# Copying and storing eight-window laps of an edge matrix whole instead of in two halves

## The chip, the cores and the metric

The kernel runs on one core of one Trainium2 chip. Its time is the device time of that core in microseconds (us). The engines are TensorE (PE in the rows, its weight loads PEld), VectorE (DVE), ScalarE (ACT), GpSimd (POOL) and SyncE (SP), which issues most of the DMAs. ScalarE copies matmul results out of PSUM to SBUF, and DMAs move SBUF data to the chip's memory (HBM). PSUM has 8 banks; the matrices here are built with four banks for each of two buffers.

## What is computed

Four graph layers over 3125 nodes of 128 features and 103,125 edges (sorted by their target), each followed by a layer norm:

```python
edge_index = jnp.stack([src, dst])
x = _layernorm(x + _L0_gnn_ref(x, src, dst, edge_weight, L0_gnn_weight, L0_gnn_b))   # weighted sum over edges
x = _layernorm(x + _L1_gnn_ref(x, edge_index, ...))                                  # attention with 4 heads
x = _layernorm(x + _L2_gnn_ref(x, Wq, Wk, Wv, Wo, edge_index))                       # dot product attention
x = _layernorm(x + _L3_gnn_ref(x, edge_index, ...))                                  # two mean aggregations
```

Every layer gathers rows of `src`, weighs them, and sums them by `dst`. The kernel does no gathers for that: it first builds two dense matrices of 3200 x 3200, the number of edges and the sum of edge weights for every pair of target and source, and then works with matrix products.

## The kernel before

The program runs stages one after the other. `edge_tables` prepares tables of the edges; `build_matrices` makes the dense matrices and writes them to HBM under the name `adjacency`; then come the aggregation of layer 0 (`agg_gcn`), the attention of layer 1, the attention of layer 2, and two aggregations of layer 3. All later stages read `adjacency` or what was made from it, and each stage ends for all engines before the next one starts. The change lies in `build_matrices` alone.

That stage goes in 132 laps (`LAPS`). A lap makes 8 windows (`LW`) of 3 rows of both matrices. Four engines work on it behind each other, and each has a loop written out four laps at a time (`each_lap`). `u` is the parity of the lap, and every buffer exists twice, one for each parity:

- VectorE (`onehots`, L462): waits on `used` until the products of the lap before last are done, then makes the planes `bm_hot` in two instructions, L472 and L476.
- TensorE (`products`, L507): waits on `copied` (L512) until the copies of the lap before last are done, so that its four PSUM banks are free, and on `made` for VectorE. Then it runs 24 products (L518).
- ScalarE (`copy_out`, L547): waits on `used` for the products, and copies the lap's four banks of PSUM to `bm_stage` (L552), in two instructions of two banks each (`HALF_BANKS`). Ahead of each half `h` it waits on `stored[u][h]` until the store of that half from the lap before last has landed.
- SyncE (`store`, L577): after each half copy it issues a store of 96 partitions x 4 windows x 200 values of f32, which is 307,200 bytes (L580), whose landing raises `stored[u][h]` by 16.

In HBM one window of one partition is a run of 800 bytes; the next window of that partition is 96 such runs further on.

After the laps each engine waits for what is outstanding, and a second pass (`redo`) goes over windows that hold too many edges for one product.

Of the kernel before, what the change touches and what calls it, by code (L numbers as in the profile page):

```python
# [18 lines left out]
ACT = mybir.ActivationFunctionType  # L19
# [29 lines left out]
KEYS = WD * HI  # L49
LW = 8  # L50
LAPS = 4 * (NP // (4 * WD * LW))
# [354 lines left out]
def build_matrices(nc, k):  # L406


    with ExitStack() as ctx:
        def sb(name, shape, dt=F32):  # L410
            return ctx.enter_context(nc.sbuf_tensor(name, shape, dt))

        def sem(name):
            return ctx.enter_context(nc.semaphore(name))
# [4 lines left out]
        stage = sb("bm_stage", [KEYS, 2, LW, 2, SL])  # L419
        ps = ctx.enter_context(nc.psum_tensor("bm_ps", [P, 8, BANK], F32))  # L420
        used, lows, made, copied, redo_step, redo_made, redo_used, redo_copied, redo_stored = map(
            sem, ("bm_used", "bm_lows", "bm_made", "bm_copied", "bm_redo_step", "bm_redo_made", "bm_redo_used",
                  "bm_redo_copied", "bm_redo_stored"))
        stored = [[sem(f"bm_stored{s}{h}") for h in range(2)] for s in range(2)]
        block = ctx.enter_context(nc.Block())
        WHY = "the tables' ranges lie inside the columns"
        BANKS = 4
        PER_BANK = LW // BANKS
        HALF_BANKS = BANKS // 2
        HALF_LW = LW // 2  # L430
        WIDE = 2 * SL
        MOST = LAPS * LW * NCH

        def each_lap(eng, work):

            with eng.Fori(0, LAPS // UNROLL) as some:
                for u in range(UNROLL):
                    work(some * UNROLL + u, u % 2, some * (UNROLL // 2) + u // 2)
# [4 lines left out]
        def each_crowded(eng, work):  # L443

            def inside(w, sizes):
                begin = table(eng, k.before, w, MOST)
                end = table(eng, k.before, w + sizes[0], MOST)
                with eng.If(begin < end):
                    if len(sizes) == 1:
                        work(w, begin, end)  # L450
                    else:
                        with eng.Fori(0, sizes[0] // sizes[1]) as i:
                            inside(eng.snap(i * sizes[1] + w), sizes[1:])
                    table(eng, k.first, w, NCH)

            inside(0, (LAPS * LW, 96, LW, 1))
# [45 lines left out]
        @block.tensor  # L502
        def _(pe):
            pe.sem_inc(used, RING)  # L504
            pe.sem_inc(copied, 4)

            def products(lap, u, nth):  # L507
                def place(i, v):
                    b, c = divmod(i, PER_BANK)
                    return ps[0:SL, BANKS * u + b, c * WIDE + SL * (v > 0):(c + 1) * WIDE]  # L510

                pe.wait_ge(copied, lap * 2 + 2)  # L512
                pe.wait_ge(made, lap + 1)
                for i in range(LW):
                    a, b = divmod(i, 2)
                    for v in range(PARTS):
                        moving = hot[:, u, 1:3, a, :, b] if v == 0 else hot[:, u, 2 + v, a, :, b]
                        last = pe.matmul(place(i, v), hot[:, u, 0, a, :, b], moving, start=i % PER_BANK == 0 and v == 0,  # L518
                                         stop=True, skip_group_check=True)
                last.then_inc(used, 1)  # L520

            def redo(w, begin, end):
                def chunk(at, start):
                    pe.wait_ge(redo_made, at + 1)
                    for v in range(PARTS):
                        last = pe.matmul(ps[0:SL, 0, SL * (v > 0):WIDE], redo_key[:], redo_oh[:, 0:2] if v == 0 else redo_oh[:, 1 + v],
                                         start=start and v == 0, stop=True, skip_group_check=True)
                    last.then_inc(redo_used, 1)

                pe.wait_ge(redo_copied, begin + 1)  # L530
                chunk(begin, True)
                with pe.Fori(begin + 1, end) as at:
                    chunk(at, False)

            each_lap(pe, products)
            pe.wait_ge(copied, 2 * LAPS + 4)
            each_crowded(pe, redo)

        @block.scalar
        def _(act):  # L540
            for s in range(2):
                for h in range(2):
                    act.sem_inc(stored[s][h], 16)
            act.sem_inc(redo_copied, 1)
            act.sem_inc(redo_stored, 16)

            def copy_out(lap, u, nth):  # L547
                act.wait_ge(used, lap + (RING + 1))
                for h in range(2):
                    bank = BANKS * u + HALF_BANKS * h  # L550
                    act.wait_ge(stored[u][h], nth * 16 + 16)
                    act.activation(stage[:, u, HALF_LW * h:HALF_LW * (h + 1)].rearrange("p (b w) v c -> p b (w v c)", b=HALF_BANKS),  # L552
                                   ps[0:KEYS, bank:bank + HALF_BANKS, 0:PER_BANK * WIDE], ACT.Copy).then_inc(copied, 1)

            def redo(w, begin, end):
                act.wait_ge(redo_used, end + 1)
                act.wait_ge(redo_stored, begin * 16 + 16)
                act.activation(stage[:, 0, 0].rearrange("p v c -> p (v c)"), ps[0:KEYS, 0, 0:WIDE], ACT.Copy
                               ).then_inc(redo_copied, 1)
                with act.Fori(begin + 1, end) as at:  # L560
                    act.sem_inc(redo_copied, 1)
                act.wait_ge(redo_copied, end + 1)
                act.dma_start(k.adj_w[:, bass.ds(w, 1), :], stage[:, 0, 0:1].rearrange("p w v c -> p w (v c)")
                              ).then_inc(redo_stored, 16)
                act.wait_ge(redo_stored, begin * 16 + 32)
                with act.Fori(begin + 1, end) as at:
                    act.sem_inc(redo_stored, 16)

            each_lap(act, copy_out)
            for s in range(2):  # L570
                for h in range(2):
                    act.wait_ge(stored[s][h], 16 * (LAPS // 2) + 16)
            each_crowded(act, redo)

        @block.sync
        def _(sp):
            def store(lap, u, nth):  # L577
                for h in range(2):
                    sp.wait_ge(copied, lap * 2 + (5 + h))
                    sp.dma_start(k.adj_w[:, bass.ds(lap * LW + HALF_LW * h, HALF_LW), :],  # L580
                                 stage[:, u, HALF_LW * h:HALF_LW * (h + 1)].rearrange("p w v c -> p w (v c)")
                                 ).then_inc(stored[u][h], 16)

            each_lap(sp, store)
            for s in range(2):
                for h in range(2):
                    sp.wait_ge(stored[s][h], 16 * (LAPS // 2) + 16)


def tile_columns(t, width=D, per_bank=4):  # L590
# [1317 lines left out]
def program(nc, ins, out):  # L1908
# [16 lines left out]
    with ExitStack() as ctx:  # L1925
# [6 lines left out]
        with ExitStack() as edges:  # L1932
            def esb(name, shape, dt=F32):
                return edges.enter_context(nc.sbuf_tensor(name, shape, dt))

            k.chunk_in = [ctx.enter_context(nc.semaphore(f"chunk_in{b}")) for b in range(BATCHES)]
            k.own_in = [ctx.enter_context(nc.semaphore(f"own_in{b}")) for b in range(BATCHES)]
            k.near = esb("near", [P, NWP // LW, 2 + PARTS, LW], BF16)
            k.before = esb("before_row", [1, NWP], I32)
            k.first = esb("first_row", [1, NWP], I32)  # L1940
            k.col_key = esb("col_key", [P, ECOL])
            k.col_low = esb("col_low", [P, ECOL])
            k.col_parts = esb("col_parts", [P, PARTS, ECOL])
            k.key_base = esb("key_base", [P, NWP])
            k.iota_low = esb("iota_low", [P, SL], I16)
            k.low_grid = esb("low_grid", [P, SL, 2], I16)
            edge_tables(nc, k)
            build_matrices(nc, k)
# [51 lines left out]
```

## Time and profile before

| | us |
|---|---|
| median of 3 runs | 2395.16 |
| lowest and highest | 2394.97 and 2396.43 |
| the profiled execution, its own time | 2394.97 |
| its span in the profile | 2393.0 |
| first copy of `build_matrices` starts | 77.94 |
| last copy of `build_matrices` starts | 399.07 |
| first load of the stage after it | 406.86 |

The span is cut into work of the engines by source line. Times inside it count from its start. A group of instructions is shown with its busy time, the mean duration of one, and the idle time of its engine just before its instructions, with what ended it. Issue to landing is the time from a DMA's issue on its queue to the semaphore that says that all of it is written.

### The profile page before, as it was taken

The numbers are of one execution on the slowest core, as the hardware profiler recorded it, in microseconds if no ns is written. First come the engines' busy times: TensorE is split into PE (matmuls) and PEld (weight loads), VectorE is DVE, ScalarE is ACT, GpSimd is POOL, SyncE is SP. The second block draws the span as 40 slices with busy tenths as digits, with TensorE's granted clock in tenths as the row PEclk, the third lists the DMA queues.
The fourth block names the chain that finished last, engine by engine and source line by source line (L and its number), as shares of the span: only waits on it lengthen the run. The fifth ranks groups of instructions, "written<-read, shape, count | busy, mean of one in ns | idle before, by whom it ended". The sixth has DMA issues, their size and how long they took to land. (4 is left out here: it accounts for less than half of the span.)

```text
span 2393.0 us, 43431 instructions
## 1 busy us (share of the span) xinstructions
PE 1886.5 (79%) x16106; PEld 1441.6 (60%) x16107; DVE 1777.8 (74%) x1696; ACT 1180.8 (49%) x2134; POOL 126.1 (5%) x221
## 2 busy tenths in 40 slices
PE   2566665995788988888988888954999998598794
PEld 2566664443566766666766666642788887355452
DVE  5999996003289999999999999754887885671474
ACT  1466664001376777777777776632666664101001
POOL 4000000000100000000000000000000000010120
PEclk9899998998799999999999999976999999799897
DMA  3699898994243124443124442114555540592592
GB/s 105 168 251 250 250 251 234 272 272 96 59 111 96 48 84 112 111 111 99 45 81 112 111 111 85 31 35 89 133 131 115 115 105 3 215 422 85 229 410 74
DMA packets 483112, 341.98 MB, mean 143 GB/s; under 512 B 323112, under 2 KB 475072, under 8 KB 476400
## 3 DMA queue, kind: packets, MB, share of 16 engines
q1 hardware_dynamic: 480688, 338.63, 50.7%
q0 software_dynamic: 720, 1.77, 0.3%
q10 hardware_dynamic: 1648, 0.83, 0.1%
q8 instruction: 37, 0.61, 0.1%
q14 instruction: 19, 0.16, 0.0%
HBM read 214.18 MB, written 127.01 MB: 143 GB/s over the span
## 5 line engine op out<-in xcount | busy, mean ns | idle before, releaser
L1223 ACT ACTIVATE exponentials<-gr_ps,att_cols 128x256 f32<-128x256 f32 (+1 forms) x1300 | 493.2, 492 | 183.9 <-PE gr_ps L1113 182.2
L1113 PE MATMUL gr_ps<-ident,gr_r 128*128 128x128 f32 x2500 | 381.9, 292 | 69.1 <-DVE gr_r L1331 67.1
L1113 PEld LDWEIGHTS gr_ps<-ident,gr_r 128*128 128x128 f32 x2500 | 284.4, 147 | 152.9 <-issue 130.1
L1144 PE MATMUL gr_ps<-exponentials,heads 128*33 128x128 f32 x5000 | 363.5, 277 | 14.1 <-DVE exponentials L1338 14.1
L1338 DVE SCALAR_TENSOR_TENSOR exponentials<-exponentials,gr_count_t 128x3072 f32<-128x3072 f32 (+1 forms) x104 | 348.9, 3354 | 22.6 <-ACT exponentials L1223 18.5
L1304 DVE CUSTOM_DVE_ANT_0 gr_unread<-gr_src_rows,gr_closed 128x3125 bf16<-128x3125 f32 (+1 forms) x100 | 344.1, 3441 | 18.2 <-ACT gr_closed L1216 17.9
L518 PE MATMUL bm_ps<-bm_hot 128*100 128x100 bf16 (+1 forms) x3168 | 222.9, 226 | 120.0 <-DVE bm_hot L476 119.9
L1144 PEld LDWEIGHTS gr_ps<-exponentials,heads 128*33 128x33 f32 x5000 | 254.2, 111 | 80.6 <-issue 56.1
L518 PEld LDWEIGHTS bm_ps<-bm_hot 128*100 128x100 bf16 x3168 | 206.2, 126 | 136.7 <-DVE bm_hot L476 136.7
L552 ACT ACTIVATE bm_stage<-bm_ps 96x800 f32<-96x800 f32 x264 | 205.9, 829 | 138.0 <-PE bm_ps L518 136.8
L814 PE MATMUL sage_ps<-sage_counts,sage_parts 128*128 128x400 bf16 x1200 | 207.7, 337 | 15.2 <-DVE sage_counts L848 15.2
L476 DVE TENSOR_TENSOR bm_hot<-bm_hot,near 128x2400 bf16<-128x2400 bf16 x132 | 185.8, 1408 | 18.9
L1331 DVE TENSOR_SCALAR gr_r<-gr_src_rows,gr_lift_u,gr_floor_u 128x3125 f32<-128x3125 f32 (+1 forms) x100 | 188.0, 1920 | 13.1 <-PE gr_ps L1113 7.5
L814 PEld LDWEIGHTS sage_ps<-sage_counts,sage_parts 128*128 128x128 bf16 x1200 | 118.5, 99 | 104.7 <-DVE sage_counts L848 16.3
L1562 PE MATMUL ar_ps<-KT,ar_left 128*128 128x400 f32 x400 | 146.1, 509 | 15.6 <-DVE ar_low_u L1653 14.0
L1581 PEld LDWEIGHTS ar_ps<-ar_pt,X 128*128 128x128 f32 x1250 | 147.1, 194 | 11.5 <-ACT ar_pt L1625 4.5
L714 PE MATMUL agg_gcn_ps<-agg_gcn_ring,agg_gcn_left 128*128 128x400 f32 x400 | 142.0, 510 | 15.1 <-DMA agg_gcn_ring<-adjacency 15.1
L1581 PE MATMUL ar_ps<-ar_pt,X 128*128 128x128 f32 x1250 | 149.3, 277 | 0.0
L472 DVE TENSOR_TENSOR bm_hot<-low_grid,near 128x1600 bf16<-128x1600 int16 x132 | 130.1, 985 | 1.8 <-PEq L504 0.9
L848 DVE CAST sage_counts<-sage_ring 128x3200 bf16<-128x3200 f32 x50 | 93.7, 1874 | 46.8 <-POOL sage_ring L804 46.8
L726 DVE COPY agg<-agg_gcn_ps 128x1600 f32<-128x1600 f32 x1 | 1.8, 1825 | 169.2 <-PE agg_gcn_ps L714 169.2
L714 PEld LDWEIGHTS agg_gcn_ps<-agg_gcn_ring,agg_gcn_left 128*128 128x128 f32 x400 | 75.0, 192 | 82.2 <-issue 29.5
(307 smaller groups left out, 1897.1 us busy)
## 6 DMA issues: line engine op xcount, KB each, us to landing
sage_ring<-count_by_source SPq DMA_DIRECT2D x50, 1600.0 KB, 9.2
adjacency<-bm_stage SPq DMA_DIRECT2D x264, 300.0 KB, 3.2
agg_gcn_ring<-adjacency SPq DMA_DIRECT2D x25, 1600.0 KB, 15.0
gr_count<-adjacency SPq DMA_DIRECT2D x25, 1600.0 KB, 9.7
ar_counts<-adjacency SPq DMA_DIRECT2D x25, 1600.0 KB, 8.4
count_by_source<-gr_count_t SPq DMA_DIRECT2D x12, 3200.0 KB, 17.2
fg_node<-gat_node_sums SPq DMA_DIRECT2D x1, 1650.0 KB, 6.1
count_by_source<-gr_count_t SPq DMA_DIRECT2D x1, 1600.0 KB, 7.1
```

Of the source, the lines that this page charges most:

```text
L476: dve.tensor_tensor(planes(2, PARTS), low.to_broadcast([P, PARTS, LW * SL]), near(2, PARTS), ALU.mult).then_inc(made, 1)
L518: last = pe.matmul(place(i, v), hot[:, u, 0, a, :, b], moving, start=i % PER_BANK == 0 and v == 0, stop=True, skip_group_check=True)
L552: act.activation(stage[:, u, HALF_LW * h:HALF_LW * (h + 1)].rearrange("p (b w) v c -> p b (w v c)", b=HALF_BANKS), ps[0:KEYS, bank:bank + ...
L714: last = pe.matmul(ps[:, b, 0:CW], left[:, u, :], ring[:, u, b * CW:(b + 1) * CW], start=False, stop=True, skip_group_check=True)
L814: last = pe.matmul(ps[:, b, 0:CW], parts[:, u, i, :], counts[:, u, b * CW:(b + 1) * CW], start=False, stop=True, skip_group_check=True)
L1113: last = pe.transpose(ps[:, i % RINGS, c:c + P], r[:, j, s * P:(s + 1) * P], k.ident[:])
L1144: last = pe.matmul(ps[j * PAIR:j * PAIR + C + 1, 7, 0:P], heads[:, h, s, :], e[:, s, j * P:(j + 1) * P], start=s == 0, stop=s == NT - 1, s ...
L1223: last = act.activation(e[:, s, 0:w], ps[:, i % RINGS, c:c + w], ACT.Exp, bias=cols[:, h, s:s + 1])
L1304: dve.tensor_tensor_reduce(out=unread[:, 0:n], in0=src_rows[:, h, 0:n], in1=closed[:, j, 0:n], scale=1.0, scalar=FLOOR, op0=ALU.subtract, ...
L1331: last = dve.tensor_scalar(r[:, j, 0:n], src_rows[:, h, 0:n], lift_u[:, h, j:j + 1], floor_u[:, h, j:j + 1], ALU.add, ALU.max)
L1338: dve.scalar_tensor_tensor(part, part, 1.0, count_t[:, first:last, 0:w], ALU.min, ALU.mult).then_inc(weighed, 1)
L1581: last = pe.matmul(ps[:, 7, 0:P], k.X[:, first + j, :], pt[:, i, j * P:(j + 1) * P], start=first + j == 0, stop=first + j == NT - 1, skip_ ...
```

## The change

Each lap's four banks are copied by one instruction of ScalarE instead of two, and leave by one store of 614,400 bytes instead of two of 307,200. There is one semaphore for each buffer of `bm_stage` instead of one for each of its halves. The counts of `copied` and `stored` follow from that. The bytes, their order in HBM, the number of buffers, and the instructions of VectorE and TensorE are the same.

```diff
-        stored = [[sem(f"bm_stored{s}{h}") for h in range(2)] for s in range(2)]
+        stored = [sem(f"bm_stored{s}") for s in range(2)]
...
-            pe.sem_inc(copied, 4)
+            pe.sem_inc(copied, 2)
...
-                pe.wait_ge(copied, lap * 2 + 2)
+                pe.wait_ge(copied, lap + 1)
...
             def copy_out(lap, u, nth):
                 act.wait_ge(used, lap + (RING + 1))
-                for h in range(2):
-                    bank = BANKS * u + HALF_BANKS * h
-                    act.wait_ge(stored[u][h], nth * 16 + 16)
-                    act.activation(stage[:, u, HALF_LW * h:HALF_LW * (h + 1)].rearrange("p (b w) v c -> p b (w v c)", b=HALF_BANKS),
-                                   ps[0:KEYS, bank:bank + HALF_BANKS, 0:PER_BANK * WIDE], ACT.Copy).then_inc(copied, 1)
+                act.wait_ge(stored[u], nth * 16 + 16)
+                act.activation(stage[:, u].rearrange("p (b w) v c -> p b (w v c)", b=BANKS),
+                               ps[0:KEYS, BANKS * u:BANKS * (u + 1), 0:PER_BANK * WIDE], ACT.Copy).then_inc(copied, 1)
...
             def store(lap, u, nth):
-                for h in range(2):
-                    sp.wait_ge(copied, lap * 2 + (5 + h))
-                    sp.dma_start(k.adj_w[:, bass.ds(lap * LW + HALF_LW * h, HALF_LW), :],
-                                 stage[:, u, HALF_LW * h:HALF_LW * (h + 1)].rearrange("p w v c -> p w (v c)")
-                                 ).then_inc(stored[u][h], 16)
+                sp.wait_ge(copied, lap + 3)
+                sp.dma_start(k.adj_w[:, bass.ds(lap * LW, LW), :], stage[:, u].rearrange("p w v c -> p w (v c)")
+                             ).then_inc(stored[u], 16)
```

The waits at the end of the stage change in the same way.

## Rows read from the trace of the kernel before

**Rows 1.** Busy time by stretch: 80 us of `build_matrices`.

```profile
core 0: us, PE busy (x) PEld busy (x) DVE busy (x) ACT busy (x) POOL busy (x), PEclk, DMA share, GB/s
120.00:200.00 80.00, 54.86 (x790) 50.80 (x791) 75.28 (x66) 50.74 (x66) 0.00 (x0) 1.00 0.90 251
```

**Rows 2.** Groups of instructions between 80 and 400 us.

```profile
L518 PE MATMUL bm_ps<-bm_hot 128*100 128x100 bf16 (+1 forms) x3125 | 218.0, 225 | 101.3 <-DVE bm_hot L476 101.2
L552 ACT ACTIVATE bm_stage<-bm_ps 96x800 f32<-96x800 f32 x262 | 204.4, 829 | 116.8 <-PE bm_ps L518 115.6 <-DMA adjacency<-bm_stage 1.0
...
L476 DVE TENSOR_TENSOR bm_hot<-bm_hot,near 128x2400 bf16<-128x2400 bf16 x130 | 183.0, 1408 | 18.6
L472 DVE TENSOR_TENSOR bm_hot<-low_grid,near 128x1600 bf16<-128x1600 int16 x129 | 127.1, 985 | 0.1
```

**Rows 3.** Instructions in order of time: start, duration, engine; two laps from 249.47.

```profile
249.47 1.56 ACT L552 ACTIVATE bm_stage<-bm_ps 96x800 f32<-96x800 f32 x2 [0.98 <-PE bm_ps L518]
249.99 0.99 DVE L472 TENSOR_TENSOR bm_hot<-low_grid,near 128x1600 bf16<-128x1600 int16 x1
...
250.12 1.67 PE L518 MATMUL bm_ps<-bm_hot 128*100 128x200 bf16 x24 [0.78 <-DVE bm_hot L476]
...
251.83 1.56 ACT L552 ACTIVATE bm_stage<-bm_ps 96x800 f32<-96x800 f32 x2 [0.81 <-PE bm_ps L518]
...
254.38 1.56 ACT L552 ACTIVATE bm_stage<-bm_ps 96x800 f32<-96x800 f32 x2 [0.99 <-PE bm_ps L518]
```

**Rows 4.** SyncE's queue in order of time: the four stores of two laps.

```profile
250.47 0.32 SPq L580 DMA_DIRECT2D adjacency<-bm_stage  x1
...
251.19 0.32 SPq L580 DMA_DIRECT2D adjacency<-bm_stage  x1
...
252.84 0.32 SPq L580 DMA_DIRECT2D adjacency<-bm_stage  x1
...
253.56 0.32 SPq L580 DMA_DIRECT2D adjacency<-bm_stage  x1
```

**Rows 5.** Line L580 alone: landings of the stores issued at 250.47, 251.19, 253.56.

```profile
DMA to landing us min/median/max: 3.4/3.4/3.4
...
DMA to landing us min/median/max: 3.7/3.7/3.7
...
DMA to landing us min/median/max: 3.5/3.5/3.5
```

**Rows 6.** Form and duration of ScalarE's copy of 1600 elements out of PSUM, elsewhere.

```profile
L721 ACT ACTIVATE agg<-agg_gcn_ps 128x1600 f32<-128x1600 f32 x1 | 1.5, 1503 | 165.9 <-PE agg_gcn_ps L714 165.9
```

**Rows 7.** The stage's first two stores, and the landing of the second.

```profile
78.96 0.37 SPq L580 DMA_DIRECT2D adjacency<-bm_stage  x1
...
79.67 0.32 SPq L580 DMA_DIRECT2D adjacency<-bm_stage  x1
...
DMA to landing us min/median/max: 3.2/3.2/3.2
```

**Rows 8.** DMA issues of the page: issues, KB each, median us to landing.

```profile
adjacency<-bm_stage SPq DMA_DIRECT2D x264, 300.0 KB, 3.2
...
adjacency<-nought SPq DMA_DIRECT2D x1, 800.0 KB, 3.4
...
gat_node_sums<-gr_node SPq DMA_DIRECT2D x48, 33.0 KB, 1.5
```

**Rows 9.** Busy time by stretch while the kernel's result is stored.

```profile
2385.40:2389.40 4.00, 0.00 (x0) 0.00 (x0) 0.00 (x0) 0.00 (x0) 0.00 (x0) 0.50 0.99 291
```

**Rows 10.** Line L580 for the store issued at 82.3, then ScalarE in order of time.

```profile
L580 SPq DMA_DIRECT2D adjacency<-bm_stage x1: 317/317/317, 82.3 to 82.3; - x1
...
DMA to landing us min/median/max: 4.4/4.4/4.4
...
86.65 1.79 ACT L552 ACTIVATE bm_stage<-bm_ps 96x800 f32<-96x800 f32 x2 [0.87 <-DMA adjacency<-bm_stage]
```

**Rows 11.** ScalarE in order of time: the second lap's copies and the last lap's.

```profile
80.53 1.56 ACT L552 ACTIVATE bm_stage<-bm_ps 96x800 f32<-96x800 f32 x2 [1.04 <-PE bm_ps L518]
...
399.07 1.56 ACT L552 ACTIVATE bm_stage<-bm_ps 96x800 f32<-96x800 f32 x2 [0.81 <-PE bm_ps L518]
```

**Rows 12.** Busy time by stretch: the stage's first products, then a later stage.

```profile
74.80:78.00 3.20, 3.13 (x28) 3.13 (x29) 2.38 (x4) 0.06 (x1) 0.00 (x0) 0.50 0.00 0
...
2230.00:2250.00 20.00, 8.46 (x30) 4.27 (x29) 3.95 (x10) 2.93 (x1) 0.97 (x3) 0.87 0.48 185
```

More of the change, by code:

```diff
@@ L428, in build_matrices @@
         PER_BANK = LW // BANKS
-        HALF_BANKS = BANKS // 2
-        HALF_LW = LW // 2
         WIDE = 2 * SL
@@ L535, in _ @@
             each_lap(pe, products)
-            pe.wait_ge(copied, 2 * LAPS + 4)
+            pe.wait_ge(copied, LAPS + 2)
             each_crowded(pe, redo)
@@ L541, in _ @@
             for s in range(2):
-                for h in range(2):
-                    act.sem_inc(stored[s][h], 16)
+                act.sem_inc(stored[s], 16)
             act.sem_inc(redo_copied, 1)
@@ L570, in _ @@
             for s in range(2):
-                for h in range(2):
-                    act.wait_ge(stored[s][h], 16 * (LAPS // 2) + 16)
+                act.wait_ge(stored[s], 16 * (LAPS // 2) + 16)
             each_crowded(act, redo)
@@ L577, in store @@
             def store(lap, u, nth):
-                for h in range(2):
-                    sp.wait_ge(copied, lap * 2 + (5 + h))
-                    sp.dma_start(k.adj_w[:, bass.ds(lap * LW + HALF_LW * h, HALF_LW), :],
-                                 stage[:, u, HALF_LW * h:HALF_LW * (h + 1)].rearrange("p w v c -> p w (v c)")
-                                 ).then_inc(stored[u][h], 16)
+                sp.wait_ge(copied, lap + 3)
+                sp.dma_start(k.adj_w[:, bass.ds(lap * LW, LW), :], stage[:, u].rearrange("p w v c -> p w (v c)")
+                             ).then_inc(stored[u], 16)
             each_lap(sp, store)
             for s in range(2):
-                for h in range(2):
-                    sp.wait_ge(stored[s][h], 16 * (LAPS // 2) + 16)
+                sp.wait_ge(stored[s], 16 * (LAPS // 2) + 16)
 def tile_columns(t, width=D, per_bank=4):
```

## The prediction, as it was made before the changed kernel was timed

> **What bounds the kernel now.** The change touches one stage, so I read that stage alone, first by stretch, then by groups, then lap by lap. By stretch, VectorE is busy 75.28 of 80 us, 94%, while ScalarE and TensorE stand at 63% and 69% [rows 1]. That points to VectorE. The groups agree: its two instructions take 985 + 1408 ns = 2.39 us a lap and are idle before them for only 18.7 us over 130 laps, 0.14 a lap, which is less than any other engine's idle time. ScalarE waited 116.8 us, of which 115.6 was ended by the products and 1.0 by a store [rows 2]. So at present the stores almost never hold anything up. The order of time gives the lap: ScalarE's copies of one buffer start at 249.47 and again at 254.38, 4.91 us for two laps, or 2.455 for one [rows 3].
>
> The same stretch also shows something that is nearly full: DMA is busy 0.90 of the time at 251 GB/s [rows 1]. Two stores of 307,200 bytes in 2.455 us are 250 GB/s, so all of that is the stores. The reader should therefore not stop at "VectorE is the bound", but ask how far each store is from being waited for. Take the two laps in turn. The first half is issued at 250.47 and lands 3.4 later, at 253.87; its buffer is wanted at 254.38. Margin: 0.51 us. The second is issued at 251.19 and lands 3.7 later, at 254.89 [rows 4, 5]. It is wanted when the second of the two copies starts, at 254.38 + (1.56 - 0.83) = 255.11 [rows 2, 3]. Margin: 0.22 us. The halves hide their stores, but only just.
>
> **The change part by part.**
>
> *The copy.* Two instructions that together take 1.56 us [rows 3] become one of 1600 elements. The trace has a copy of 1600 elements of f32 out of PSUM at 1.503 us [rows 6], with 128 partitions instead of 96; the duration should hang on the elements of a partition. Taken: 1.50 us. By itself that saves 0.06 us a lap on ScalarE, which isn't the bound, so it saves nothing.
>
> *The start of the store.* The first half's store is now issued at 250.47, 1.00 us after the copies start at 249.47; the second at 251.19, 0.16 after they end at 249.47 + 1.56 = 251.03 [rows 3, 4]. The whole store can only be issued after the whole copy: 1.50 + 0.16 = 1.66 us after its start. Half of the bytes leave 0.66 us later than before, and the other half at about the same point.
>
> *The landing of 614,400 bytes, X.* No row has such a store, so I bound it. Nearest are two half stores of one lap, seen as one: from the first issue to the second landing. The first lap, with idle DMA queues, gives 79.67 + 3.2 - 78.96 = 3.91 us [rows 7]. In the steady state one lap gives 251.19 + 3.7 - 250.47 = 4.42, the next 253.56 + 3.5 - 252.84 = 4.22 [rows 4, 5]. The 0.72 us between the two issues hardly lengthens these, since the first half alone keeps DMA busy for 1.2 us at 251 GB/s. From below: a store of 33 KB lands in 1.5 us [rows 8], which I take as the part that doesn't hang on size. The bytes at the 291 GB/s of the final store (512-byte rows) [rows 9] take 2.11 us, so X = 3.6. At the rate of the store of zeros, 819,200 bytes in 3.4 - 1.5 = 1.9 us [rows 8], they would take 1.43 and X would be 2.9; that one has rows of 6,250 bytes against 800 here. I take 4.05, midway between 3.91 and 4.22, because a lap that waits leaves the queues emptier than they are now, but not idle. For the range I keep 3.6 to 4.4.
>
> *The wait.* A landing restarts ScalarE at once: issue at 82.26 (the row rounds it to 82.3) and landing after 4.4 fits the copy at 86.65 [rows 10]. So one buffer's way round is copy 1.50 + issue 0.16 + landing 4.05 = 5.71 us, and it must go round once in two laps, against 4.91 today. With one semaphore a buffer, the copy can no longer begin on a half whose store has landed. In terms of the two laps above: the whole store would be issued at 251.13 and land at 255.18, and the copy wanted to start at 254.38. It is 0.80 us late, every two laps.
>
> *Who waits for that.* Behind the waiting instruction on ScalarE stands its copy, and with it the release of four PSUM banks. TensorE needs them for the lap after next (`copied`, L512), and VectorE needs TensorE's `used`. There is some slack: TensorE starts 24 products 2.46 us apart and needs 1.67 [rows 3], so the copy can fall about 1.6 us behind before TensorE feels it (copies from 249.47 end at 251.03, next products into those banks start some 1.55 later, at about 252.6). This slack is spent once, in the first few laps; after that the ring of buffers turns at the pace of its slowest loop. It doesn't shorten the stage, since the end is the end of the last store, and that lies in the slow loop itself. The PSUM loop (copy 1.50, products 1.67 and two handovers) is about 3.5 us in two laps and doesn't decide.
>
> *The sum.* Copies 0 and 1 wait for no store and stay where they are. From copy 1, at 80.53, to copy 131, at 399.07, the odd buffer goes round 65 times in 318.5 us, 4.90 each [rows 11]. Now 65 x 5.71 = 371.2 us: +52.6. After the last copy's start the last store lands 1.66 + 4.05 = 5.71 later; now it is 251.19 + 3.7 - 249.47 = 5.42: +0.3. Nothing else moves: the next stage starts after the last landing and does the same work. Two semaphores and 132 issues fewer cost or bring nothing, as SyncE waits most of the time. Total +53 us on the profiled execution's own 2394.97 (span 2393.0), which is 0.2 below the median of the runs: 2448 us, +2.2%.
>
> **The rivals.** Below, 0.2%, or about 5 us, is what a measurement of this kernel can tell from no change.
>
> - *The whole store is hidden anyway (not slower).* This happens from X = 4.91 - 1.66 = 3.25 down. It needs 614,400 bytes in 1.75 us, or 351 GB/s; the store of zeros speaks for such a rate, the 291 GB/s of the last store and the 251 of the stage against it. VectorE would stay the bound: 2395 us. 8%. Faster than before has 2%: a shorter copy on an engine that waits buys nothing, and I see no row for more.
> - *One large store lands sooner than two halves seen as one.* If X is 3.4, as for the 800 KB store [rows 8], the way round is 5.06 us and the time 2395 + 65 x 0.16 = 2405; at X = 3.7 it is 2425. Against it speaks that the bytes in flight are the same runs of 800 bytes. 15% for 2400 to 2430. The Trainium skill, DMA: Bandwidth & Descriptors, section Anatomy of one DMA (fitted for the GpSimd path), gives a store 2.0 us plus its bytes at 436 GB/s; an estimate by that page is 3.41 us here, and about 2406 in the sum, and the same page's rules advise to merge small transfers. The trace's own 300 KB stores, with a median of 3.2 [rows 8], stand against 2.7 by that estimate, so here the page is on the low side under this load.
> - *DMA falls behind as in the full state.* If X stays at 4.42 although DMA has more room, the way round is 6.08, and the time is 2395 + 65 x 1.18 = 2472. 15% for 2466 and more.
> - *TensorE's clock falls.* In the first products the granted clock is 0.50, the lower level of 1.2 GHz, and a lap of products takes about 3 us (3.13 us of them lie in this stretch of 3.20, one lap and a few instructions) [rows 12]. If the longer idle time in each lap, 1.2 us instead of 0.78, brought this back, TensorE would bound a lap at 3.1 us: 131 x 0.65 = +85, or 2480. A later stretch with TensorE busy 8.46 of 20 us was granted 0.87 [rows 12], and here it stays near 60%. 3%, and it counts within the case above.
>
> **How the numbers follow.** The forecast's case, X from 3.8 to 4.3, is 60% and spans 2431 to 2465; its middle is 2448. Then 15% for 2400 to 2430, 15% above 2466, 8% unchanged, 2% faster. A range of 2410 to 2474 leaves out the unchanged and faster cases, the fastest part of the second and the slowest of the third, about 2 in 10. Slower by over 0.2%: 0.90; within 0.2%: 0.08; faster: 0.02.
>
> **What would show it.** In the profile after, L552 should stand 132 times with a mean near 1500 ns, and its idle time, about 1.35 us a lap or 175 us in all, should be ended by the store, no longer by TensorE. L580 should show 132 stores of 600 KB with a landing near 4.05. The stage's DMA rate should fall from 251 to about 215 GB/s (614,400 bytes in 2.86 us), VectorE's share in it from 94% to about 84%, and the last copy should start near 452 us. The stages after it should take as long as before. The prediction is wrong if a store of 600 KB lands in under 3.25 us, or if the lap's stores overlap in a way that the landing grows with the wait; and it is wrong in kind if ScalarE's waits are still ended by TensorE.

## The result, and the profile after

| | before | after |
|---|---|---|
| median, us | 2395.06 | 2458.73 |
| lowest to highest, us | 2394.75 to 2396.43 | 2454.09 to 2460.06 |
| the profiled execution, its own time | 2394.97 | 2459.91 |
| its span | 2393.0 | 2458.0 |

The ratio is 1.0262, with a 95% interval from 1.0244 to 1.0279: the change makes the kernel 2.6% slower, or 63.7 us. 2448 was forecast, with a range from 2410 to 2474.

First the waits of the changed kernel between 80 and 440 us (who waited for whom, us in total, times, longest):

```profile
ACT bm_stage L547 <- DMA adjacency<-bm_stage: 175.9, 122, 2.4
PEld bm_ps L516 <- ACT bm_stage L547: 143.4, 105, 2.3
PE bm_ps L516 <- ACT bm_stage L547: 123.2, 94, 2.2
DVE bm_hot L470 <- PE bm_ps L516: 51.9, 44, 2.1
```

Read from the top, this is the chain that the prediction named: the store holds ScalarE, ScalarE holds TensorE, and TensorE holds VectorE. Before, ScalarE waited 115.6 us for the products and 1.0 for a store [rows 2]. Then the tile `bm_stage` of the same kernel:

```profile
L547 ACT ACTIVATE bm_stage<-bm_ps x132: 1500/1500/1502, 77.7 to 462.1; 96x1600 f32<-96x1600 f32 x132
...
  DMA adjacency<-bm_stage: 187.4, 130
  PE bm_ps L516: 21.4, 2
...
DMA to landing us min/median/max: 4.0/4.1/5.1
```

130 of 132 copies wait for a store. The last one starts at 462.1, against 399.07 before [rows 11], so 63.0 of the 65.0 us by which the span grew lie inside this stage's laps. The group of the first load after the stage starts at 470.30, against 406.86. The rest of the kernel took 1.6 us longer.

The order of time of the changed kernel shows how two laps lie. This is where the first surprise is:

```profile
250.94 1.50 ACT L547 ACTIVATE bm_stage<-bm_ps 96x1600 f32<-96x1600 f32 x1 [2.28 <-DMA adjacency<-bm_stage]
...
252.49 4.69 PE L516 MATMUL bm_ps<-bm_hot 128*100 128x200 bf16 x48 [2.11 <-ACT bm_stage L547]
252.61 8.34 SPq L573 DMA_DIRECT2D adjacency<-bm_stage  x4
252.97 1.50 ACT L547 ACTIVATE bm_stage<-bm_ps 96x1600 f32<-96x1600 f32 x1 [0.53 <-DMA adjacency<-bm_stage]
...
256.81 1.50 ACT L547 ACTIVATE bm_stage<-bm_ps 96x1600 f32<-96x1600 f32 x1 [2.34 <-DMA adjacency<-bm_stage]
...
258.95 1.50 ACT L547 ACTIVATE bm_stage<-bm_ps 96x1600 f32<-96x1600 f32 x1 [0.64 <-DMA adjacency<-bm_stage]
```

The copies don't stand evenly: 2.03 us from one to the next, then 3.84, then 2.14. They go in pairs. From the odd buffer's first copy at 79.64 to its last at 462.10 there are 65 rounds of 5.884 us, against 4.90 before. The busy time by stretch of the same few microseconds shows what the pairs do to the DMA queues and to TensorE's clock (columns as in rows 1):

```profile
250.00:252.00 2.00, 0.38 (x7) 0.25 (x4) 1.89 (x2) 1.06 (x1) 0.00 (x0) 1.00 0.98 282
252.00:254.00 2.00, 1.51 (x16) 1.51 (x17) 1.41 (x1) 1.47 (x2) 0.00 (x0) 0.70 0.30 88
254.00:256.00 2.00, 2.00 (x21) 2.00 (x20) 0.68 (x1) 0.47 (x1) 0.00 (x0) 0.50 0.99 268
256.00:258.00 2.00, 1.18 (x18) 1.05 (x16) 1.86 (x3) 1.19 (x1) 0.00 (x0) 0.94 0.92 264
258.00:260.00 2.00, 1.64 (x24) 1.54 (x24) 1.86 (x2) 1.36 (x2) 0.00 (x0) 1.00 0.34 96
...
120.00:200.00 80.00, 50.39 (x652) 47.55 (x650) 64.20 (x56) 40.51 (x27) 0.00 (x0) 0.91 0.75 211
```

DMA is busy 0.92 to 0.99 while a pair of stores runs and 0.30 to 0.34 in the two-microsecond stretches between the pairs. Over 80 us it carries 211 GB/s instead of 251 [rows 1]. The granted clock goes from 1.00 to 0.50, the lower level of 1.2 GHz, after TensorE stood idle for 2.11 us, and comes back.

### The profile page after: what moved, and what is told of

It is laid out like the page before. It is cut to its first block and busy times, and to the rows that moved or that the text cites. A ratio compares the mean times of both kernels' runs of the same rounds, so it can differ in the third digit from the quotient of the medians.

```text
span 2458.0 us, 42767 instructions
## 1 busy us (share of the span) xinstructions
PE 1914.9 (78%) x16106; PEld 1469.6 (60%) x16107; DVE 1782.7 (73%) x1696; ACT 1175.3 (48%) x2002; POOL 124.0 (5%) x221
## 5 line engine op out<-in xcount | busy, mean ns | idle before, releaser
L516 PE MATMUL bm_ps<-bm_hot 128*100 128x100 bf16 (+1 forms) x3168 | 245.6, 240 | 158.9 <-ACT bm_stage L547 131.6
L516 PEld LDWEIGHTS bm_ps<-bm_hot 128*100 128x100 bf16 x3168 | 231.6, 139 | 172.9 <-ACT bm_stage L547 152.6
L547 ACT ACTIVATE bm_stage<-bm_ps 96x1600 f32<-96x1600 f32 x132 | 198.1, 1500 | 208.8 <-DMA adjacency<-bm_stage 187.4
```

The lines of the kernel that those rows point to most:

```text
L547: act.activation(stage[:, u].rearrange("p (b w) v c -> p b (w v c)", b=BANKS), ps[0:KEYS, BANKS * u:BANKS * (u + 1), 0:PER_BANK * WIDE], A ...
```

## The experiments

"Round" below is the time from a buffer's copy to its next one, which is two laps. It is taken from the second lap's copy to the last lap's, over 65 rounds. The starts of copies come from each kernel's profiled execution, the medians and ranges from all of its runs, and a ratio compares with the kernel before on the same chip. The diffs are shortened; those of w_both and two_parts are against the kernel before, all others against the changed kernel.

**w_both: half copies and half stores, but the first copy waits for both stores.**

```diff
                 for h in range(2):
-                    bank = BANKS * u + HALF_BANKS * h
                     act.wait_ge(stored[u][h], nth * 16 + 16)
+                for h in range(2):
+                    bank = BANKS * u + HALF_BANKS * h
```

> The kernel before, with its half copies and half stores, but the first half copy of a lap also waits for the second half store of the lap before last. Theory (a buffer's way round sets the pace): copies 1.56 + issue 0.16 + landing of the second half store 3.7 = 5.42 us in two laps against 4.90, 65 times: about 2429 us, and the copies' idle time is ended by the stores. Rival (what costs is the store of 614,400 bytes, not the waiting for a whole lap): within a few us of 2395.

Measured: 2409.2 us, ratio 1.0055 (1.0038 to 1.0072). ScalarE in order of time, its second lap and its last:

```profile
79.64 1.56 ACT L553 ACTIVATE bm_stage<-bm_ps 96x800 f32<-96x800 f32 x2 [0.30 <-PE bm_ps L518]
...
410.79 1.56 ACT L553 ACTIVATE bm_stage<-bm_ps 96x800 f32<-96x800 f32 x2 [1.64 <-DMA adjacency<-bm_stage]
```

The kind was right and the size was not: the stores end the waits (128.7 us of idle time in 130 waits), but a round is (410.79 - 79.64) / 65 = 5.09 us, not 5.42. The sum used 3.7 us for the landing of the second half store, the longer of the two landings that were read [rows 5]. Over the whole stage the second halves took 3.43 us on the mean before, and 3.26 in this kernel. So part of the miss is the choice of row and part that the landing got shorter; 5.09 - 1.56 - 0.16 leaves 3.37, which also holds the 0.1 us that ScalarE takes to start after a landing. Waiting for a whole lap costs 0.19 us a round, 12.6 us in all. That is the small part.

**copy_halves: whole stores, but the copy in two instructions.**

```diff
-                act.activation(stage[:, u].rearrange(...), ps[0:KEYS, BANKS * u:BANKS * (u + 1), ...], ACT.Copy).then_inc(copied, 1)
+                for h in range(2):
+                    act.activation(stage[:, u, LW // 2 * h:LW // 2 * (h + 1)].rearrange(...),
+                                   ps[0:KEYS, BANKS * u + 2 * h:BANKS * u + 2 * h + 2, ...], ACT.Copy).then_inc(copied, 1)
...
-                sp.wait_ge(copied, lap + 3)
+                sp.wait_ge(copied, lap * 2 + 6)
```

> The changed kernel with its whole stores, but the copy in two instructions again. Theory: the way round grows by 1.56 - 1.50 = 0.06 us in two laps, +4 us on the changed kernel's 2459: 2463. Rival (the copy of four banks in one instruction is what costs): back to 2395 to 2430.

Measured: 2464.1 us (2460.9 to 2465.9), ratio 1.028 (1.0256 to 1.0305), 1 us from what was expected. The copy instruction plays no part. This kernel and w_both differ only in the store: one of 614,400 bytes behind both copies, or one of 307,200 behind each. That difference alone is 55 us, and it holds most of the loss.

**four_buffers: the changed kernel with four buffers of `bm_stage`.**

```diff
-        stage = sb("bm_stage", [KEYS, 2, LW, 2, SL])
+        stage = sb("bm_stage", [KEYS, 4, LW, 2, SL])
...
-                act.wait_ge(stored[u], nth * 16 + 16)          # lap of the same parity
+                act.wait_ge(stored[q], turn * 16 + 16)         # q = lap modulo 4
```

> The changed kernel with four buffers of bm_stage and four semaphores, so that a copy waits for the store four laps back. Theory: a way round of 5.9 us in four laps is hidden behind VectorE's 4 x 2.455, so 2395 us, and the copies' idle time is ended by the products again. Rival (whole stores can't be moved faster than the 211 GB/s that the changed kernel shows): it stays near 2455.

Measured: 2398.7 us against 2396.6 before on the same chip, ratio 1.001 (1.000 to 1.0019). The tile `bm_stage` of this kernel:

```profile
L548 ACT ACTIVATE bm_stage<-bm_ps x132: 1499/1499/1503, 78.1 to 398.9; 96x1600 f32<-96x1600 f32 x132
...
  PE bm_ps L516: 144.8, 132
...
DMA to landing us min/median/max: 4.0/4.0/4.4
```

The same whole copies and whole stores, at the same 250 to 251 GB/s as before the change, and nobody waits for them: all of the idle time is ended by the products. The stores still take 4.0 us to land. So the loss is one of latency in a ring of two buffers, not of DMA throughput, and the rival falls.

**one_buffer and one_buffer_split: what a lap's store takes alone.** Both use buffer 0 for every lap, so each copy waits for the store just before it. one_buffer_split issues the lap's store as two halves, as split_stores below does.

```diff
-                act.wait_ge(stored[u], nth * 16 + 16)
-                act.activation(stage[:, u]...
+                act.wait_ge(stored[0], lap * 16 + 16)          # one_buffer_split: lap * 32 + 32
+                act.activation(stage[:, 0]...
```

> The changed kernel with one buffer of bm_stage: each copy waits for the store just before it, so no two stores are in flight together. A lap is then 1.50 + 0.16 + X. Theory A (the 4.22 us of the changed kernel are 3.9 of a lone store and the rest from a neighbour in flight): X about 3.9, a lap 5.56, about 2803 us in all. Theory B (a store of 614,400 bytes takes 4.2 us by itself): a lap 5.88, about 2845 us.

> The kernel with one buffer, with the lap's store as two of 307,200 bytes issued one behind the other. One whole store gave 5.69 us a lap. Theory A (split stores help only by what happens between neighbours in flight): 5.65 to 5.75 us a lap, 2815 to 2830 us. Theory B (two stores are moved faster than one, alone too): 5.5 us a lap or less, below 2800 us.

Measured: 2821.7 us and 2802.5 us, one run each. ScalarE in order of time, first the kernel with one whole store a lap:

```profile
77.52 1.50 ACT L547 ACTIVATE bm_stage<-bm_ps 96x1600 f32<-96x1600 f32 x1 [20.81 <-PE bm_ps L516]
...
822.57 1.50 ACT L547 ACTIVATE bm_stage<-bm_ps 96x1600 f32<-96x1600 f32 x1 [4.17 <-DMA adjacency<-bm_stage]
...
DMA to landing us min/median/max: 4.0/4.0/4.0
```

and the one with two half stores:

```profile
77.95 1.50 ACT L547 ACTIVATE bm_stage<-bm_ps 96x1600 f32<-96x1600 f32 x1 [20.46 <-PE bm_ps L516]
...
804.73 1.50 ACT L547 ACTIVATE bm_stage<-bm_ps 96x1600 f32<-96x1600 f32 x1 [4.03 <-DMA adjacency<-bm_stage]
```

131 laps each: 5.69 us with a whole store, 5.55 with two halves. Less the copy and the issue (1.66), that leaves 4.03 us for a lone whole store and 3.89 for a lone pair of halves; the trace's own time from the first issue to the last landing is 3.98 and 3.85 on the mean. The first answer lies between theories A (3.9) and B (4.22) of its run; the second between A (5.65 and more) and B (5.5), nearer to B. So one large DMA lands about 0.14 us later than two, even alone. The two kernels ran on different chips, but each has 131 laps, and these overlap little (5.67 to 5.74 us with a whole store, and with halves 5.49 to 5.65 in nine of ten). In the changed kernel the mean landing is 4.13 us, so there something is added to it.

**split_stores and quarter_stores: a whole copy, then two or four stores.**

```diff
-                sp.dma_start(k.adj_w[:, bass.ds(lap * LW, LW), :], stage[:, u]...).then_inc(stored[u], 16)
+                for h in range(2):                             # quarter_stores: range(4), two windows each
+                    sp.dma_start(k.adj_w[:, bass.ds(lap * LW + LW // 2 * h, LW // 2), :],
+                                 stage[:, u, LW // 2 * h:LW // 2 * (h + 1)]...).then_inc(stored[u], 16)
```

The next copy of the buffer waits for all of them (32 or 64 instead of 16).

> The changed kernel with its whole copy, but the lap leaves in two stores of 307,200 bytes, issued one behind the other after the copy, and the next copy waits for both. Theory (what counts is when the bytes may start, not in how many DMAs they go): within 5 us of the changed kernel's 2459. Rival 1 (a large DMA is itself slow): about 2430. Rival 2 (each DMA has a fixed cost of its own in the queue): slower than 2470.

> Like split_stores, with four stores of 153,600 bytes behind each copy. If smaller pieces are what helps, it is faster than the 2444 us of two halves: 2430 to 2440. If SyncE's issues (0.32 us each, and the last one about 1 us behind the first) weigh more, it is slower: 2450 and more.

Measured: 2444.0 us (2442.3 to 2446.2) and 2443.1 us (2441.6 to 2445.5), ratios 1.0195 (1.0179 to 1.0211) and 1.0195 (1.0178 to 1.0213). The theory for split_stores said within 5 us of 2459 and missed: two stores are 15 us faster than one, and neither rival's number was met. Four are not clearly faster than two, so it isn't "the smaller the better"; that run met neither of its numbers. ScalarE with two stores, in order of time, with its second lap and its last:

```profile
79.98 1.50 ACT L547 ACTIVATE bm_stage<-bm_ps 96x1600 f32<-96x1600 f32 x1 [0.34 <-PE bm_ps L516]
...
250.68 1.50 ACT L547 ACTIVATE bm_stage<-bm_ps 96x1600 f32<-96x1600 f32 x1 [1.35 <-DMA adjacency<-bm_stage]
...
253.35 1.50 ACT L547 ACTIVATE bm_stage<-bm_ps 96x1600 f32<-96x1600 f32 x1 [1.17 <-DMA adjacency<-bm_stage]
...
256.38 1.50 ACT L547 ACTIVATE bm_stage<-bm_ps 96x1600 f32<-96x1600 f32 x1 [1.53 <-DMA adjacency<-bm_stage]
...
448.24 1.50 ACT L547 ACTIVATE bm_stage<-bm_ps 96x1600 f32<-96x1600 f32 x1 [2.21 <-DMA adjacency<-bm_stage]
```

The copies are 2.67 and 3.03 us apart, nearly even, where the whole store makes pairs. The round is (448.24 - 79.98) / 65 = 5.67 us. This kernel is the step between w_both (5.09) and the changed kernel (5.88): its bytes go in the same two DMAs as in w_both, but both start after the whole copy. That alone takes it most of the way. In quarter_stores the copies do stand in pairs at times (250.37, 252.54, 256.15, 258.13), and its round, 5.62 us from 80.15 to 445.14, is no longer for it; so pairs don't lengthen every round.

**spaced and spaced_wide: do the pairs cost anything?** Each adds one unrelated instruction of ScalarE behind every copy, so that the next copy can't follow so soon.

```diff
                                ps[0:KEYS, BANKS * u:BANKS * (u + 1), 0:PER_BANK * WIDE], ACT.Copy).then_inc(copied, 1)
+                act.wait_ge(idle, lap + 1)
+                act.activation(spare[:], k.col_key[:], ACT.Copy).then_inc(idle, 1)       # spaced_wide: 1600 elements
```

> The changed kernel with one more instruction of ScalarE behind each copy, of about 1.02 us, that copies 896 unrelated elements to a spare tile. It keeps the copies of two laps at least 2.5 us apart, where they are now 2.05 and 3.8 apart by turns. Theory (the landing grows from 4.03 to 4.22 us because two stores are in flight together): with more work the kernel gets faster, a way round of 5.70 to 5.75 instead of 5.88, 2447 to 2450 us. Rival (the distance plays no part): 2459 us or more.

> Like spaced, but the unrelated instruction has 1600 elements (about 1.5 us instead of 0.94), since the first one kept the copies only 2.24 us apart, less than a store's time in the queues. Now they are at least 2.8 apart, near the even 2.94. Theory (the neighbour in flight costs 0.2 us of the way round): 5.66 to 5.75 us, 2445 to 2450 us. Rival (the distance plays no part; the whole store lands in 4.22 us whenever DMA is used this much): 2459.

Measured: 2459.4 us (2456.6 to 2463.0) for spaced and 2451.5 us (2450.8 to 2453.7) for spaced_wide, ratios 1.0259 (1.0245 to 1.0273) and 1.0233 (1.0219 to 1.0248). The first met the number of its rival (2459 or more), but it isn't the test that was meant: its instruction took 0.94 us and the closer copies still came 2.24 us apart, not 2.5. Its mean landing did fall, from 4.13 us to 4.06, but the second copy of each pair now had to wait for the added instruction, and the round stayed at 5.87. The second in order of time:

```profile
250.77 1.49 ACT L550 ACTIVATE bm_stage<-bm_ps 96x1600 f32<-96x1600 f32 x1
252.16 1.53 ACT L553 ACTIVATE bm_spare<-col_parts 128x1600 f32<-128x1600 f32 x1
253.68 1.50 ACT L550 ACTIVATE bm_stage<-bm_ps 96x1600 f32<-96x1600 f32 x1
...
256.50 1.49 ACT L550 ACTIVATE bm_stage<-bm_ps 96x1600 f32<-96x1600 f32 x1
```

and its tile `bm_stage`:

```profile
  DMA adjacency<-bm_stage: 1.2, 2
...
DMA to landing us min/median/max: 4.0/4.0/4.6
```

Evenly spaced, the stores are waited for only twice. ScalarE itself is now the bound (79.9 of 80 us busy), at a round of 5.73 us here (250.77 to 256.50) and 5.77 over the stage, and that is still shorter than the 5.88 of the changed kernel, whose ScalarE does half of the work. The time lies 1.5 us above the theory's 2445 to 2450 and 7 below the rival's 2459. All five runs of spaced_wide lie below the lowest of spaced, and below those of the changed kernel (2454.1 and up), but by 0.4 us at the closest; they were not all timed on one chip, and the intervals of the ratios of spaced_wide (to 1.0248) and of the changed kernel (from 1.0244) just touch. The rounds in the traces say the same as the times: 65 x (5.884 - 5.765) = 7.7 us. The full effect may be a little larger, since ScalarE cuts it off.

**two_parts and two_parts_four: how much room was there before?** Both leave out the third bf16 part of every weight in the laps.

```diff
-                dve.tensor_tensor(planes(2, PARTS), low.to_broadcast([P, PARTS, LW * SL]), near(2, PARTS), ALU.mult
+                dve.tensor_tensor(planes(2, 2), low.to_broadcast([P, 2, LW * SL]), near(2, 2), ALU.mult
...
-                    for v in range(PARTS):
+                    for v in range(2):
```

> The kernel before, but it leaves out the third bf16 part of each weight in the laps, in VectorE's second instruction (1600 elements instead of 2400) and in TensorE's products (16 instead of 24). VectorE then needs about 2.0 us a lap instead of 2.455. Theory (the half stores were only just hidden): the stores take over as the bound near 2.33 us a lap, the rate at which DMA moves 614,400 bytes while it is busy, so about 2380 us, and the copies wait for stores. Rival (DMA had room left): a lap of 2.0 us, 2335.

> Whole copies and stores with four buffers, and the same third part left out. With four buffers no landing is waited for, so the lap shows what DMA can move. Theory: 2.1 to 2.33 us a lap (291 to 264 GB/s), 2350 to 2380 us, not slower than the same with two buffers of half stores. Rival (whole stores are moved less well than half ones): slower than two_parts.

Measured: 2371.9 us (2368.2 to 2373.2), ratio 0.9889 (0.9873 to 0.9904), and 2377.4 us (2366.2 to 2383.9), ratio 0.9907 (0.9879 to 0.9935). Busy time by stretch of two_parts:

```profile
120.00:200.00 80.00, 49.79 (x569) 43.88 (x567) 69.04 (x71) 58.91 (x71) 0.00 (x0) 0.94 0.95 270
```

Half copies and half stores carry 270 GB/s here with DMA at 0.95, or 614,400 bytes in 2.28 us. VectorE's two instructions were cut to 990 + 992 ns, 0.41 us less a lap, and the lap got only 0.18 shorter (2.27 us from the second lap to the last); the copies now wait 203 times for a store, 72.4 us in all, where it was 1.0 us before. That is close to the theory's 2.33 us and far from the rival's 2.0. So the forecast's remark that the halves "hide their stores, but only just" holds: a floor stood at 2.28 us a lap, close under the 2.455. Whole stores with four buffers moved 258 to 265 GB/s in their three stretches of 80 us and landed after 7.5 us in the median; their time is inside the 2350 to 2380 us that were expected, and whether they are really slower than halves in this full state the two overlapping intervals leave open. Of all kernels here only these two beat the kernel before, and only by leaving work out.

## Why the prediction was right, and where its size was off

*The bound before, and the margins of 0.51 and 0.22 us.* Right. two_parts shows how near the stores were.

*The copy at 1.50 us and worth nothing.* Right: 1500 ns in the profile after, and copy_halves costs 5 us more than the changed kernel, where 4 were worked out.

*The issue at 1.66 us after the copy's start.* Right: 252.61 - 250.94 = 1.67, and 1.68 on the mean.

*The landing of the whole store, X = 4.05 us, and the restart after it.* Here the sum was short. The odd buffer's round is 5.884 us where 5.71 was forecast, and 65 x 0.17 is the 11 us between the forecast 2448 and the measured 2459. Three terms share the 0.17. X is one: from issue to landing the odd buffer's stores took 4.11 us on the mean (all stores 4.13). The restart is another: the prediction said that a landing restarts ScalarE "at once" and priced it at nothing, but the copy starts 0.08 us after the landing in the odd buffer's rounds (0.02 in the even one's). The issue adds 0.02. In detail, once as the sum counts (the round, or a lone store's lap, less 1.66, which holds the restart too), and once as the mean from the first issue to the last landing in the trace, without the first two laps:

| case | by the round, us | in the trace, us | source |
|---|---|---|---|
| two half stores, no neighbour | 3.89 | 3.85 | one_buffer_split |
| one whole store, no neighbour | 4.03 | 3.98 | one_buffer |
| one whole store, neighbours 2.8 to 2.9 us apart | | 3.99 | spaced_wide |
| one whole store, neighbours 2.45 us apart | | 4.03 | four_buffers |
| one whole store, in pairs 2.0 us apart | 4.22 | 4.13 | the changed kernel |

The bound of 3.91 read from the first lap's two halves [rows 7] was good to 0.06 for two halves; taking them for one store missed 0.13 to 0.14. The two laps of the steady state that gave 4.42 and 4.22 [rows 4, 5] were long ones: the mean of that stage before is 4.17. The reason given for 4.05, "a lap that waits leaves the queues emptier", is true on average (211 GB/s) and false at the moment that counts. The ring fell into pairs, so that DMA is nearly full while the two stores of a pair land, and nearly empty after them. With a neighbour 2.45 us away a store lands only 0.05 us later than alone; in the pairs it is 0.15. The prediction named stores that overlap and land later as a sign of being wrong, and this is a small case of it: that X came out near 4.05 owes something to two errors of opposite sign, the landing of one store taken from two and the pairs not foreseen on one side, the long laps of the stage before on the other.

*Who waits, and the slack that is spent once.* Right, as the four lines of waits show. The last copy was forecast near 452 and started at 462.1; ScalarE's idle time at 175 us, ended by the stores, and those waits were 187.4; DMA at 215 GB/s and was 211; VectorE at 84% and was 64.20 of 80, 80%. All four miss the same way, by the longer round. The odd buffer's first copy came 0.9 us earlier than the sum had it, which takes 1 us back.

*The rivals.* The hidden store (8%) didn't happen, since X is far from 3.25. A landing of 3.4 to 3.7 (15%) didn't either. The third (X stays at 4.42, 15%) didn't come in its size, although the miss lies on its side. By the Trainium skill, DMA: Bandwidth & Descriptors, section Anatomy of one DMA (fitted for the GpSimd path), the landing was estimated at 3.41 us; the lone store measured 3.98, and here the measurement decides. The Trainium skill, same page, section Rules for kernel authors, advises one transfer over all partitions in place of two to disjoint partition halves. The halves here are another split, of windows, each over all 96 partitions, and for them one_buffer against one_buffer_split shows two to be the faster: 5.69 us a lap with one, 5.55 with two. The rate of the store of zeros was no nearby row: its rows are 6,400 bytes long (the prediction says 6,250), eight times those of this stage.

*TensorE's clock.* It was a rival with 3%, argued from a lap with 1.2 us of idle time. In fact it fell now and then (0.91 over a stretch of 80 us, against 1.00), as at 252.49 after 2.11 us without products, a gap that the pairs make. It cost nothing that can be seen: ScalarE waited 0.5 us for the products between 80 and 440 us. spaced_wide and split_stores, without such pairs, were granted 1.00 in the same stretches.

*The parts of the loss,* by rounds of the odd buffer: waiting for a whole lap, 4.90 to 5.09 us (w_both), is 0.19. Starting both stores only after the whole copy, with the copy in one instruction, is 5.09 to 5.67 (split_stores); the single copy saves 0.05 to 0.06 in that (copy_halves against the changed kernel), so the late start costs about 0.63, some 40 of the 64 us. That includes that SyncE issues the second store 0.5 us behind the first, so later than in w_both. One DMA in place of two is 5.67 to 5.88, the remaining 0.22. How these 0.22 divide isn't shown by a run that keeps all else: alone the large DMA costs 0.14, and spreading the pairs took back 0.12.

What stays open: why the whole stores fall into pairs and stay there while half stores stand nearly evenly, why ScalarE restarts 0.08 us after one buffer's landing and 0.02 after the other's, and why one DMA of 614,400 bytes is slower than two. Its packets aren't slower: those of 800 bytes took 46.4 ns on the mean in one_buffer and 46.6 in one_buffer_split. The trace doesn't say which DMA engine moved which packet.

## What to carry to other kernels

A store behind a ring of two buffers has a deadline, and the share of busy time doesn't show it: take each store's issue and landing and compare with the start of the copy that reuses its buffer. Merging two transfers moves the first half's start to the end of the whole, and where the margin is a few tenths of a microsecond, that turns a hidden store into the bound. A deeper ring takes it back: here two more buffers, 12,800 bytes of SBUF in each of 96 partitions. When the landing is the loop's longest part, its distance to the neighbour can matter (0.15 us of landing here), and the restart of the waiting engine belongs in the sum. Don't take an average rate for the state of the queues, nor two rows for the mean of a stage.

## What the runs showed of the hardware that was not expected

- One store of 614,400 bytes in 800-byte runs lands 0.13 us later than two of half the size issued 0.5 us apart, with nothing else in flight (3.98 and 3.85 us from the first issue in the trace, one execution each).
- Two buffers' loops that share the DMA engines need not settle at even distances. Here they locked at 2.0 and 3.8 us, and an added ScalarE instruction of 1.5 us per lap took 7.7 us off the stage (the times are 2458.7 and 2451.5 us).
- After a store's landing ScalarE's waiting copy started 0.02 us later for the even buffer and 0.08 us later for the odd one, the same in all rounds of the changed kernel.
- With VectorE lightened, the 16 DMA engines carried 270 GB/s of 800-byte runs in half stores, at 0.95 busy.
